# A perceiver block on eight cores: prologue with packed small loads, two load queues, roots and splits on VectorE, and ones products ahead of the first rows

## The chip, the cores and the metric

The kernel runs on all 8 cores of one Trainium2 chip. The time is that of the slowest core, in microseconds (us) of device time, and the median over runs is compared. Engines: PE is TensorE (PEld its weight loads), DVE is VectorE, ACT is ScalarE, POOL is GpSimd, SP is SyncE, which issues all loads before the change.

## The reference

The input is x (64 batches of 32 rows, 256 columns) and a context of 64 batches of 257 rows. What is computed, cut to its three steps:

```
x = x + xattn(layernorm(x), ctx, ctx)     # softmax attention, 16 heads of 16, 257 keys
x = x + attn(layernorm(x))                # feature-map attention; its key maximum runs over all rows
x = x + ffn(layernorm(x))                 # mixture attention with 8 experts, then a feed-forward part
layernorm(x) = (x - mean) / sqrt(var + 1e-5)
```

## The kernel before, in words

The function `perceive` does the first two steps, `mixture_attention` and `feed_forward` the third. Because the key maximum of the second step runs over all rows, every core computes the cross attention of all 64 batches. Rows of x go in 16 tiles of 128 (`TILES`), four batches each (`BPT`). One step of the loop (`tile_steps`) is one batch. Each engine has a list of its own, written out by hand, and semaphores order them against one another.

In float32r a matrix is split in a rounded part (hi) and a rest (lo), and a product takes three matmuls (hi hi, hi lo, lo hi). So each context batch is rounded by ACT (`round_ctx`, L532) and split by POOL (`split_ctx`, L395). TensorE projects it to keys (`project_k`, L1034, 12 matmuls in two chunks) and values (`project_v`, L1047, 12 matmuls). Key chunks are rounded by ACT (`round_k`, L545) and split by DVE (`split_k`, L719). The queries of a tile are projected by TensorE (`project_features`, L1012), copied and rounded by ACT (`copy_q` L519, `round_q` L540), split by DVE (`split_q`, L715) and spread per head with a mask by POOL (`spread`, L399: two operations for q_hi, two for q_lo). Scores are L1060, maxima L724, exponentials L558. A batch's last key is handled apart: its values are projected for all batches at once (L1235), copied by DVE (L897), stored to DRAM and read back in rows (L330, L297).

The work around the change is the prologue, the part of each list ahead of the loop:

- A small block ahead of `perceive` has DVE set `ones` (L2252); the main block starts after it.
- SP (L285 to L330) issues x's tiles 0 and 1, wk, context batch 0, ident, wq, bk, bq, head_mask, wv, ctx_last, context batches 1 to 3, x's tile 2, wo, bo_rows, bv. A ring of four slots holds context batches; batch 4 waits until batch 0 is split.
- DVE takes statistics and moments (L697, L704), splits wk (L885), normalizes tile 0 (L687) once POOL has the root, splits wv (L888), scales the q bias (L890), splits q and keys 0 and 1, copies the last key's values, and normalizes tile 1.
- POOL sets memory (L438 to L444), finds the reciprocal roots of tiles 0 and 1 by a bit guess and three Newton steps (`refine_rstd`, L370 to L391), splits context batches 0 and 1, spreads q, and splits batch 2.
- ACT rounds wk, batches 0 and 1, copies the turned rows (L503), rounds wv (L610) and batch 2, then does q and the keys.
- PE turns the normalized rows (L998), projects keys 0, q, the last key's values, keys 1 and values 0, and enters the loop with the scores of batch 0.

DVE has its own form of the root already, for the last tile of all (`refine_last`, L821 to L830), with scalar_tensor_tensor in place of pairs of POOL's operations.

## Time and profile before

| | us |
|---|---|
| median of 3 runs | 656.95 (654.62 to 675.39) |
| the profiled execution | 656.62 |
| its slowest core's span | 654.8 (cores: 652.3 to 654.8) |
| PE busy in the span | 614.9 (94%) |
| first score product | 22.18 after the span's start |

The profile is of one execution on its slowest core. Times in its timeline count from the span's first instruction. The difference between the execution's own time and the span, 1.8 us, lies around the instructions.

### The profile page before, as it was taken

To read this page: it belongs to the slowest core of one execution; us is meant where nothing else is said; L and a number is where in the kernel's file an instruction comes from. 1 tells how busy PE (TensorE), PEld (TensorE's weight loads), DVE (VectorE), ACT (ScalarE), POOL (GpSimd) and SP (SyncE) were. 2 spreads that over 40 slices of the span, in tenths; PEclk is the share of its full clock that TensorE was granted. 3 is DMA by queue.
4 is the path that set the end of the run, shared out by engine and by line. 5 is a ranking of instruction groups with operands and counts; after the bars stand their busy time and mean duration, and the time that the engine had idled before them with its cause. 6 is when DMAs were issued, how large, how long until landed. Compare 5 with 4: busy or idle time off the path is not lost. (4 is left out here: it accounts for less than half of the span.)

```text
span 654.8 us, 23570 instructions; the slowest of 8 cores (652.3 to 654.8 us)
## 1 busy us (share of the span) xinstructions
PE 614.9 (94%) x9729; PEld 557.8 (85%) x9729; DVE 472.5 (72%) x1010; ACT 390.4 (60%) x902; POOL 360.1 (55%) x565
## 2 busy tenths in 40 slices
PE   2899999999999999999999999998788899999996
PEld 2789899999999999999999999987686778888876
DVE  2557766766777668676776776768669988787866
ACT  2667677667686776776767768564452343434541
POOL 5564654654665447456666564526118686666442
PEclk9999999999999999999999999999799999999998
DMA  6252222332323221222222121000054554242000
GB/s 184 48 133 72 71 76 71 90 89 62 86 52 102 76 71 44 70 53 49 64 45 71 44 62 45 14 8 2 3 177 179 129 183 173 86 149 91 2 2 17
DMA packets 42538, 49.84 MB, mean 76 GB/s; under 512 B 24184, under 2 KB 27964, under 8 KB 42432
## 3 DMA queue, kind: packets, MB, share of 16 engines
q1 hardware_dynamic: 42432, 48.33, 26.3%
q8 instruction: 78, 1.28, 0.8%
q14 instruction: 28, 0.23, 0.1%
HBM read 45.94 MB, written 0.33 MB: 71 GB/s over the span
## 5 line engine op out<-in xcount | busy, mean ns | idle before, releaser
L558 ACT ACTIVATE xa_probs<-xa_score,xa_neg_max 128x257 f32<-128x257 f32 x256 | 107.9, 476 | 78.6 <-DVE xa_neg_max L724 78.4
L395 POOL TENSOR_TENSOR xa_ctx_lo<-xa_ctx_ring,xa_ctx_hi 128x516 fp32r<-128x516 f32 x64 | 83.0, 1298 | 96.5 <-ACT xa_ctx_hi L532 96.5
L724 DVE TENSOR_REDUCE xa_neg_max<-xa_score 128x2 f32<-128x514 f32 x128 | 87.5, 685 | 11.2 <-PE xa_score L1060 10.4
L1034 PE MATMUL xa_kbank<-xa_ctx_hi,xa_wk_hi 128*128 128x258 f32 x256 | 79.7, 311 | 1.9 <-DVE xa_kT_lo L719 1.2
L719 DVE SCALAR_TENSOR_TENSOR xa_kT_lo<-xa_kbank,xa_bk,xa_kT_hi 128x258 fp32r<-128x258 f32 x128 | 61.2, 480 | 25.9 <-ACT xa_kT_hi L545 25.9
L1034 PE MATMUL xa_kbank<-xa_ctx_hi,xa_wk_lo 128*128 128x258 f32 x256 | 72.8, 284 | 0.0
L1034 PE MATMUL xa_kbank<-xa_ctx_lo,xa_wk_hi 128*128 128x258 f32 x256 | 72.7, 284 | 0.0
L1047 PE MATMUL xa_vbank<-xa_wv_hi,xa_ctx_hi 128*128 128x256 f32 x256 | 71.9, 281 | 0.0
L1047 PE MATMUL xa_vbank<-xa_wv_hi,xa_ctx_lo 128*128 128x256 f32 x256 | 71.8, 281 | 0.0
L1047 PE MATMUL xa_vbank<-xa_wv_lo,xa_ctx_hi 128*128 128x256 f32 x256 | 71.7, 280 | 0.0
L728 DVE COPY xa_probsT<-xa_score 128x512 f32<-128x512 f32 x64 | 44.2, 691 | 31.8 <-PE xa_score L1069 31.7
L545 ACT ACTIVATE xa_kT_hi<-xa_kbank,xa_bk 128x258 fp32r<-128x258 f32 x128 | 61.8, 483 | 2.0 <-PE xa_kbank L1034 2.0
L1034 PEld LDWEIGHTS xa_kbank<-xa_ctx_hi,xa_wk_hi 128*128 128x128 f32 x256 | 48.8, 191 | 10.9 <-issue 1.6
L420 POOL TENSOR_TENSOR xa_last_part<-xa_v_last_rows,xa_probs 128x68 f32<-128x68 f32 x64 | 20.1, 313 | 65.1 <-issue 55.5
L1081 PEld LDWEIGHTS xa_vbank<-xa_v,xa_probsT 128*32 128x32 f32 x4096 | 43.1, 110 | 14.0 <-issue 9.8
L1527 POOL TENSOR_TENSOR mo_gated_o<-mo_o,mo_gate 128x512 f32<-128x512 f32 x32 | 37.0, 1156 | 32.6 <-ACT mo_o L1596 32.6
L1081 PE MATMUL xa_vbank<-xa_v,xa_probsT 128*32 128x17 f32 x4096 | 49.8, 186 | 3.1 <-ACT xa_probsT L562 3.0
L1034 PEld LDWEIGHTS xa_kbank<-xa_ctx_lo,xa_wk_hi 128*128 128x128 f32 x256 | 49.1, 192 | 0.0
L1034 PEld LDWEIGHTS xa_kbank<-xa_ctx_hi,xa_wk_lo 128*128 128x128 f32 x256 | 48.9, 191 | 0.0
L1047 PEld LDWEIGHTS xa_vbank<-xa_wv_hi,xa_ctx_hi 128*128 128x128 f32 x256 | 48.3, 189 | 0.1
L1047 PEld LDWEIGHTS xa_vbank<-xa_wv_hi,xa_ctx_lo 128*128 128x128 f32 x256 | 48.1, 188 | 0.0
L1047 PEld LDWEIGHTS xa_vbank<-xa_wv_lo,xa_ctx_hi 128*128 128x128 f32 x256 | 48.1, 188 | 0.0
(371 smaller groups left out, 1836.5 us busy)
## 6 DMA issues: line engine op xcount, KB each, us to landing
xa_ctx_ring<-in_ctxT SPq DMA_DIRECT2D x64, 258.0 KB, 3.0
mo_wv_raw<-in_mo_wv SPq DMA_DIRECT2D x16, 512.0 KB, 4.6
mo_wo_raw<-in_mo_wo SPq DMA_DIRECT2D x16, 512.0 KB, 4.8
xa_o_rows<-xa_o_part SPq DMA_DIRECT2D x248, 8.0 KB, 1.8
xa_v_last_rows<-v_last_dram SPq DMA_DIRECT2D x64, 34.0 KB
mo_wqk_raw<-in_mo_wqk SPq DMA_DIRECT2D x4, 512.0 KB, 5.9
mo_wv_raw<-in_ff_w SPq DMA_DIRECT2D x4, 512.0 KB, 3.5
x<-in_x SPq DMA_DIRECT2D x14, 128.0 KB, 2.8
```

Of the source, the lines that this page charges most:

```text
L395: nc.gpsimd.tensor_tensor(ctx_lo[:, n % CTX_PARTS], ctx_ring[:, n % BPT], ctx_hi[:, n % CTX_PARTS].bitcast(F32), ALU.subtract).then_inc(ct ...
L420: nc.gpsimd.tensor_tensor(last_part[:, n % 2], v_last_rows[:, n % BPT], probs[:, n % 2, :, KEYS - 1:KEYS].to_broadcast([P, GROUPS, VALUE_C ...
L545: nc.scalar.activation(kT_hi[:, n % 2, c], kbank[c][:, 0:KEY_COLS], ACT.Identity, bias=bk[:, c:c + 1]).then_inc(k_rounded[c], 1)
L558: nc.scalar.activation(probs[:, n % 2, gr], score[:, gr, 0:KEYS], ACT.Exp, bias=neg_max[:, gr:gr + 1]).then_inc(probs_ready, 1)
L719: nc.vector.scalar_tensor_tensor(kT_lo[:, n % 2, c], kbank[c][:, 0:KEY_COLS], bk[:, c:c + 1], kT_hi[:, n % 2, c].bitcast(F32), ALU.add, AL ...
L724: nc.vector.tensor_reduce(neg_max[:, 2 * c:2 * c + 2], score[:, 2 * c:2 * c + 2, 0:KEYS], AX_X, ALU.max, negate=True).then_inc(max_ready, 1)
L728: nc.vector.tensor_copy(probsT[:, 1], score[:, 0] if n == BATCHES - 1 else late_turned).then_inc(pT_copied[1], 1)
L1034: ins = nc.tensor.matmul(kbank[c][:, 0:KEY_COLS], w[:, d, feats], part[:, n % CTX_PARTS, d], start=(k == 0), stop=(k == 5))
L1047: ins = nc.tensor.matmul(vbank[:, c * DIM:(c + 1) * DIM], part[:, n % CTX_PARTS, d, keys], w[:, d], start=(k == 0), stop=(k == 5))
L1081: ins = nc.tensor.matmul(heads_out[rows, gr], probsT[:, gr // 2, 2 * kc + gr % 2, rows], v[:, n % 2, kc, GROUP_HEADS * gr + j], start=(kc ...
L1527: nc.gpsimd.tensor_tensor(gated_o[:, h % 2].rearrange("p (e d) -> p e d", e=EXPERTS), o[:, h].unsqueeze(1).to_broadcast([P, EXPERTS, MOE_D ...
```

## The change

- The block for `ones` is gone. DVE sets `ones` as its first instruction in the main block, with a semaphore `g.ones_set`.
- ident, bk, bq, bv and head_mask are packed on the host in one array `firsts` (128 rows of 138 numbers) and loaded by one DMA. The tiles of these names become slices of it.
- SP now issues x, context batch 0, firsts, and context batches 1 to 3. ACT issues wk, wq, wv and ctx_last, ahead of its other work.
- DVE finds the roots of tiles 0 and 1 (`refine_first`, with a helper `refine` that `refine_last` shares), splits wk and context batches 0 and 1 (`split_first_ctx`), and spreads q_lo of tile 0. The normalization of tile 1 moves into the loop's first step.
- POOL splits wv, spreads q_hi of tile 0, and waits for the spreads of q_lo ahead of the split of batch 2.
- ACT copies the turned rows ahead of rounding batch 1, and rounds batch 2 behind q.
- PE multiplies `ones` by `ones` 18 times into a bank that is overwritten later, then turns the rows, projects q, and then keys 0.

```diff
+FIRSTS = P + 3 * CH + GROUP_HEADS
...
+FIRST_PRODUCTS = 18
...
+        def spread(engine, to, part, t, c):
+            wide = [P, BPT, GROUP_HEADS, SEQ]
+            return engine.tensor_tensor(to[:, t % 2, c], part[:, c].bitcast(F32).rearrange("p (b q) -> p b q", b=BPT).unsqueeze(2).to_broadcast(wide),
+                                        head_mask[:, :].unsqueeze(1).unsqueeze(3).to_broadcast(wide), ALU.mult)
+
+        def wait_split(engine, n):
+
+            if n < EARLY:
+                engine.wait_ge(first_split, n + 1)
+            else:
+                engine.wait_ge(ctx_split, n - EARLY + 1)
...
-            sp.dma_start(wk[:, :, :], io["xa_wk"]).then_inc(wk_loaded, 16)
...
-            sp.dma_start(g.ident[:, :], io["ident"]).then_inc(q_loaded, 16)
-            sp.dma_start(wq[:, :, :], io["xa_wq"]).then_inc(q_loaded, 16)
-            for dst, src in ((bk[:, :], "xa_bk"), (bq[:, :], "xa_bq"), (head_mask[:, :], "head_mask")):
-                sp.dma_start(dst, io[src]).then_inc(q_loaded, 16)
-            sp.dma_start(wv[:, :, :], io["xa_wv"]).then_inc(wv_loaded, 16)
-            sp.dma_start(ctx_last[:, :, :], io["ctx_last"]).then_inc(wv_loaded, 16)
-            for n in range(1, BPT):
+            sp.dma_start(g.firsts[:, :], io["firsts"]).then_inc(firsts_loaded, 16)
+            load_batch(1)
+            for n in range(EARLY, BPT):
...
-            sp.dma_start(bv[:, :], io["xa_bv"]).then_inc(late_loaded, 16)
...
-            refine_rstd(0, slice(0, EARLY), slice(0, 1))
-            split_ctx(0)
-            split_ctx(1)
-            pool.wait_ge(q_loaded, 16 * 5)
+            pool.wait_ge(w_rounded, 2)
+            nc.gpsimd.tensor_tensor(wv_lo[:, :, :], wv[:, :, :], wv_hi[:, :, :].bitcast(F32), ALU.subtract).then_inc(wv_split, 1)
+            pool.wait_ge(firsts_loaded, 16)
+            pool.wait_ge(q_rounded, 1)
             for c in range(CH):
-                spread_q(0, c)
-                spread_q_lo(0, c)
+                spread(nc.gpsimd, q_heads_hi, q_hi, 0, c).then_inc(first_spread, 1)
+            pool.wait_ge(q_spread, CH)
             split_ctx(2)
...
+            for to, name, loaded in ((wk, "xa_wk", wk_loaded), (wq, "xa_wq", q_loaded), (wv, "xa_wv", wv_loaded), (ctx_last, "ctx_last", wv_loaded)):
+                nc.scalar.dma_start(to[:, :, :], io[name]).then_inc(loaded, 16)
             act.wait_ge(wk_loaded, 16)
             nc.scalar.activation(wk_hi[:, :, :], wk[:, :, :], ACT.Copy).then_inc(w_rounded, 1)
             round_ctx(0)
+            copy_turned(tile_area[1], xn_turned, 1, xnT, xnT_copied)
             round_ctx(1)
-            copy_turned(tile_area[1], xn_turned, 1, xnT, xnT_copied)
             act.wait_ge(wv_loaded, 32)
             nc.scalar.activation(wv_hi[:, :, :], wv[:, :, :], ACT.Copy).then_inc(w_rounded, 1)
-            round_ctx(2)
             act.wait_ge(bq_ready, 1)
             copy_q(0, first_q_area)
             round_q(0)
+            round_ctx(2)
             for n in range(2):
...
+            def refine(slot, kind, step):
+
+                var = g.norm_moments[:, slot, kind, 1:2]
+                v, e, p, r, first = (z[:, slot, kind:kind + 1] for z in (half_var, var_eps, product, g.norm_rstd, guess))
+                nc.vector.tensor_scalar(v, var, LN_EPS, -0.5, ALU.add, ALU.mult)
+                nc.vector.tensor_scalar(e, var, LN_EPS, None, ALU.add).then_inc(step, 1)
+                dve.wait_ge(step, 1)
+                nc.vector.tensor_scalar(first.bitcast(I32), e.bitcast(I32), -0.5, float(RSQRT_BITS), ALU.mult, ALU.add).then_inc(step, 1)
+                for k in range(NEWTON_STEPS):
+                    old = first if k == 0 else r
+                    dve.wait_ge(step, 2 * k + 2)
+                    nc.vector.scalar_tensor_tensor(p, old, v, old, ALU.mult, ALU.mult).then_inc(step, 1)
+                    dve.wait_ge(step, 2 * k + 3)
+                    nc.vector.scalar_tensor_tensor(r, p, 1.5, old, ALU.add, ALU.mult).then_inc(step, 1)
+                dve.wait_ge(step, 2 * NEWTON_STEPS + 2)
+
+            def refine_first(t):
+
+                dve.wait_ge(moments_done, 1)
+                refine(t, 0, first_steps[t])
...
+            def split_first_ctx(n):
+                dve.wait_ge(ctx_rounded, n + 1)
+                nc.vector.tensor_tensor(ctx_lo[:, n], ctx_ring[:, n], ctx_hi[:, n].bitcast(F32), ALU.subtract).then_inc(first_split, 1)
...
+            nc.vector.memset(g.ones[:, :], 1.0).then_inc(g.ones_set, 1)
             dve.wait_ge(x_loaded, 16)
             find_stats(range(EARLY), 0, 0)
             find_moments(range(EARLY), slice(0, 1), 1)
+            refine_first(0)
+            normalize(0, 0, 0, xn, xn_ready)
             dve.wait_ge(w_rounded, 1)
-            nc.vector.tensor_tensor(wk_lo[:, :, :], wk[:, :, :], wk_hi[:, :, :].bitcast(F32), ALU.subtract).then_inc(w_split, 1)
-            normalize_x(0)
-            dve.wait_ge(w_rounded, 2)
-            nc.vector.tensor_tensor(wv_lo[:, :, :], wv[:, :, :], wv_hi[:, :, :].bitcast(F32), ALU.subtract).then_inc(w_split, 1)
-            dve.wait_ge(q_loaded, 16 * 5)
+            nc.vector.tensor_tensor(wk_lo[:, :, :], wk[:, :, :], wk_hi[:, :, :].bitcast(F32), ALU.subtract).then_inc(wk_split, 1)
+            split_first_ctx(0)
+            refine_first(1)
+            dve.wait_ge(firsts_loaded, 16)
             nc.vector.tensor_scalar(bq_scaled[:, :], bq[:, :], HEAD_DIM ** -0.5, None, ALU.mult).then_inc(bq_ready, 1)
+            split_first_ctx(1)
             split_q(0)
-            for n in range(2):
-                for c in range(CH):
-                    split_k(n, c)
+            dve.wait_ge(q_split, 1)
+            for c in range(CH):
+                split_k(0, c)
+            for c in range(CH):
+                spread(nc.vector, q_heads_lo, q_lo, 0, c).then_inc(q_spread, 1)
+            for c in range(CH):
+                split_k(1, c)
...
-            normalize_x(1)
...
-                if b == 0 and t > 0 and is_tile(t + 1):
+                if b == 0 and is_tile(t + 1):
...
-            pe.wait_ge(q_loaded, 16 * 5)
+            pe.wait_ge(g.ones_set, 1)
+            for _ in range(FIRST_PRODUCTS):
+                nc.tensor.matmul(vbank[:, 0:P], g.ones[:, :], g.ones[:, :], start=True, stop=True)
+            pe.wait_ge(firsts_loaded, 16)
             turn(tile_area[1], xn, xn_ready, 1, xn_turned)
-            pe.wait_ge(w_split, 1)
+            pe.wait_ge(q_loaded, 16)
+            project_features(first_q_area, wq, xnT, xnT_copied, 1, q_projected)
+            pe.wait_ge(wk_split, 1)
             project_k(0)
-            project_features(first_q_area, wq, xnT, xnT_copied, 1, q_projected)
             pe.wait_ge(wv_loaded, 32)
             for d in range(CH):
                 ins = nc.tensor.matmul(ptrans[0:BATCH, 0:DIM], ctx_last[:, d], wv[:, d], start=(d == 0), stop=(d == CH - 1))
             ins.then_inc(last_projected, 1)
             project_k(1)
-            pe.wait_ge(w_split, 2)
+            pe.wait_ge(wv_split, 1)
...
-        ones_set = sem("ones_set")
-        with nc.Block() as block:
-            @block.vector
-            def _(dve):
-                nc.vector.memset(g.ones[:, :], 1.0).then_inc(ones_set, 1)
-                dve.wait_ge(ones_set, 1)
-
+        g.ones_set = sem("ones_set")
...
+    to["firsts"] = np.concatenate([np.eye(P), to.pop("xa_bk"), to.pop("xa_bq"), to.pop("xa_bv"), mask], 1)
```

## Rows read from the trace of the kernel before

**Rows 1.** Head of the page: span; engines' busy us, share, instructions
```profile
span 654.8 us, 23570 instructions; the slowest of 8 cores (652.3 to 654.8 us)
...
PE 614.9 (94%) x9729; PEld 557.8 (85%) x9729; DVE 472.5 (72%) x1010; ACT 390.4 (60%) x902; POOL 360.1 (55%) x565
```

**Rows 2.** Waits of PE, 22 to 448 us: us in total, times, longest
```profile
PE xa_vbank L1081 <- ACT xa_probsT L562: 3.0, 9, 0.8
...
PE xa_kbank L1034 <- POOL xa_ctx_lo L395: 0.7, 1, 0.7
```

**Rows 3.** Timeline, 0 to 7 us: start us, us, what ran [idle before <-releaser]
```profile
0.84 0.17 DVE L2252 MEMSET ones<- 128x128 f32 x1 [0.84 <-PEq L2338]
1.50 1.28 ACT L605 ACT_TABLE_LOAD   x1 [1.50 <-PEq L2249]
...
1.50 0.45 SPq L285 DMA_DIRECT2D x<-in_x  x1
...
2.01 0.45 SPq L286 DMA_DIRECT2D xa_wk<-in_xa_wk  x1
...
4.99 0.75 DVE L697 BATCH_NORM_STATS2 xa_stats<-x 128x6 f32<-128x256 f32 x2 [3.98 <-DMA x<-in_x]
...
5.78 0.25 DVE L704 BATCH_NORM_AGGREGATE norm_moments<-xa_stats 128x2 f32<-128x6 f32 x2
...
6.12 0.63 ACT L605 ACTIVATE xa_wk_hi<-xa_wk 128x512 fp32r<-128x512 f32 x1 [3.33 <-DMA xa_wk<-in_xa_wk]
```

**Rows 4.** Timeline, 10 to 13 us, the end of POOL's roots and what follows
```profile
10.67 1.34 DVE L687 TENSOR_SCALAR xa_xn<-x,norm_moments,norm_rstd 128x256 f32<-128x256 f32 x1 [3.20 <-POOL norm_rstd L391]
...
12.16 0.66 PE L998 MATMUL xa_kbank<-ident,xa_xn 128*128 128x128 f32 x2 [12.16 <-DVE xa_xn L687]
```

**Rows 5.** Timeline, 15 to 20 us, TensorE's products at two paces
```profile
15.20 1.74 PE L1012 MATMUL xa_vbank<-xa_xnT,xa_wq 128*128 128x128 f32 x8
...
16.87 1.08 PE L1235 MATMUL xa_ptrans<-xa_wv,xa_ctx_last 128*64 128x256 f32 x4
...
19.15 0.36 PE L1034 MATMUL xa_kbank<-xa_ctx_hi,xa_wk_hi 128*128 128x258 f32 x1 [1.20 <-DVE xa_kT_lo L719]
...
19.34 0.28 PE L1034 MATMUL xa_kbank<-xa_ctx_lo,xa_wk_hi 128*128 128x258 f32 x1
...
19.46 0.28 PE L1034 MATMUL xa_kbank<-xa_ctx_hi,xa_wk_lo 128*128 128x258 f32 x1
```

**Rows 6.** Stretch 3 to 5 us (last two columns: DMA share, GB/s)
```profile
3.00:5.00 2.00, 0.00 (x0) 0.00 (x0) 0.01 (x1) 0.00 (x0) 1.70 (x4) 1.00 0.90 253
```

**Rows 7.** Timeline, 448 to 452 us: the last root on DVE, beside POOL
```profile
448.22 2.03 POOL L435 TENSOR_TENSOR xa_ctx_ring<-la_v_all,la_batch_cols 128x1088 f32<-128x1088 f32 x1 [0.81 <-DVE la_v_all L784]
...
448.26 0.15 DVE L821 TENSOR_SCALAR xa_half_var<-norm_moments 128x1 f32<-128x1 f32 x1
...
448.70 1.57 DVE L828 SCALAR_TENSOR_TENSOR xa_product<-xa_guess,xa_half_var 128x1 f32<-128x1 f32 x1
...
450.49 0.22 DVE L828 SCALAR_TENSOR_TENSOR xa_product<-norm_rstd,xa_half_var 128x1 f32<-128x1 f32 x1
...
451.19 0.16 DVE L830 SCALAR_TENSOR_TENSOR norm_rstd<-xa_product,norm_rstd 128x1 f32<-128x1 f32 x1
```

**Rows 8.** Timeline, 6 to 21 us: a split, and ACT's copies
```profile
6.78 0.69 DVE L885 TENSOR_TENSOR xa_wk_lo<-xa_wk,xa_wk_hi 128x512 fp32r<-128x512 f32 x1 [0.75 <-ACT xa_wk_hi L605]
...
17.04 0.62 ACT L519 ACTIVATE xa_qT<-xa_vbank,xa_bq_scaled 128x128 f32<-128x128 f32 x2 [2.10 <-PE xa_vbank L1012]
...
18.02 0.82 ACT L545 ACTIVATE xa_kT_hi<-xa_kbank,xa_bk 128x258 fp32r<-128x258 f32 x2
```

**Rows 9.** Timeline, 22 to 24 us: the loop begins
```profile
22.10 0.51 DVE L687 TENSOR_SCALAR xa_xn<-x,norm_moments,norm_rstd 128x256 f32<-128x256 f32 x1
...
22.18 0.39 PE L1060 MATMUL xa_score<-xa_kT_hi,xa_q_heads_hi 64*128 64x258 f32 x2
...
22.43 2.59 POOL L395 TENSOR_TENSOR xa_ctx_lo<-xa_ctx_ring,xa_ctx_hi 128x516 fp32r<-128x516 f32 x2
```

76 lines of the change are left out of this document (33 added, 43 removed).

## The prediction

> **What bounds the kernel now.** I read the page's head first, then the waits of PE, then the timeline of the first 24 us, then the DMA by stretch. The page shows PE busy for 614.9 us of a span of 654.8, 94% [rows 1]. The waits from 22 to 448 us (the batch loop) show a largest group of 3.0 us in nine waits, and one of 0.7 us that stands at the loop's head [rows 2]: the loop is TensorE's own work, so whatever brings its start forward should carry through to the end, unless a batch then waits for something else. The change touches the prologue, the stretch until the first score product at 22.18 us [rows 9]. In that stretch TensorE does nothing until 12.16. It waits for the normalized rows, and these wait for POOL's Newton steps: DVE sat idle for 3.20 us before xn, and xn then took 1.34 us beside a POOL operation, against 0.51 us at 22.10 [rows 4, 9].
>
> **The block boundary.** Ones was set at 0.84 in a block of its own, and the main block's first instructions ran at 1.50 on ACT and SP [rows 3]. With the memset moved, the main block should start at 0.84: everything shifts by 0.66 us. The memset itself, 0.17 us, lies ahead of DVE's wait for x. The final wait of ACT for ones costs nothing, being met since 1.0 us.
>
> **Loads.** The SP queue loses nine issues (wk, ident, wq, bk, bq, the mask, wv, ctx_last, and bv later) and gains one, the packed small load; at 0.45 us each [rows 3] plus a gap it reaches batch 1's load some 4 us sooner. ACT issues four, about 1.9 us from 0.84 to 2.75; its table load of 1.28 us follows, until 4.05, which wk's landing hides. If the table load stands first, wk is issued at 2.12 instead.
> When does x land? Before, issue to landing was 3.49 us (1.50 to 4.99), and wk, issued 0.51 us later, landed at 6.12 [rows 3]. If x is undisturbed it lands at 4.33. At worst it lands when both are through: 6.12 - 0.66 = 5.46. The engines were 90% busy at 253 GB/s while these loads ran [rows 6], so two queues can't both have the full rate; I take 5.1, towards the upper end.
> The Trainium skill ("DMA: Bandwidth & Descriptors", section "Issuing engines are not separate DMA queues") says that loads started by different engines interleave on the same 16 DMA engines and that only issue time is saved. By that rule x would land with wk, at 5.46, and the sum below would be 0.36 us worse; by the row of an undisturbed x it would be 0.77 us better.
> Later loads: 256 KB at 253 GB/s are 1.0 us, so 2.5 us of x's 3.49 don't depend on size. x, wk, batch 0 and wq are 1,026 KB, or 4.1 us of transfer: landed by about 7.4; the packed load, behind some 1,160 KB, by 7.9. TensorE needs it at 8.5, a margin of 0.6 us.
>
> **VectorE's chain, which becomes the critical one.** From x to the moments took 1.04 us (4.99 to 6.03) [rows 3]: 6.15. One root on DVE took from 448.26 to 451.35, 3.09 us, but its first scalar_tensor_tensor took 1.57 us where the same operation later took 0.22; it ended with POOL's two-input operation (448.22 to 450.25) [rows 7]. Without it a root is 3.09 - 1.35 = 1.74 us. POOL is done with its memsets before 6.15, so the first root is clear: 7.9, and xn (0.51) at 8.4, where it was 12.01. TensorE thus starts real work 3.6 us earlier. Then wk_lo, 0.69 [rows 8], to 9.1; batch 0's split, of the same size, to 9.8; the second root, 1.74, to 11.55; the bias, 0.15 like DVE's other tensor_scalar of a column or two [rows 7], to 11.7. ACT's copy of q waits for that bias, though TensorE will have its q projection done by about 10.3 (8.4, about 1.0 for the turn and ACT's copy, eight passes at 0.109): the second root is what is late next.
> POOL's new wv_lo costs some 1.3 us (one of the two splits in 2.59 us [rows 9]) and starts when wv is rounded, which I put at 11.1, in the second root or just behind it. A hit costs up to 1.35 us, a miss nothing; I put in half the likely 0.9: the bias at 12.15.
> The Trainium skill ("GPSIMD Engine Reference", section "1. Specifications") says that GpSimd's SBUF interfaces are shared with VectorE and contend with VectorE instructions that have two SBUF inputs. It speaks against the change, which puts such instructions on DVE beside POOL; the 1.57 against 0.22 us agrees. By it a hit in the root is certain whenever the two overlap, and the sum would be 0.45 us worse.
>
> **From q to the loop.** ACT's two copies and the rounding of q took 0.98 us (17.04 to 18.02) [rows 8]: 13.15. The rounding of batch 2, now ahead of the keys, adds 0.63 (like wk's [rows 3]): 13.8. The first key chunk is rounded in 0.41 [rows 8]: 14.2. DVE splits it in about 0.45, an estimate from ACT's 0.41: 14.65. By then DVE's batch 1 split and the split of q are done, even if POOL holds the former until 12.5. TensorE's products for keys 1 and values 0 took 3.03 us, 19.15 to 22.18 [rows 5, 9]: the loop starts at 17.7, 4.5 us sooner.
> The spreads are divided: POOL's two of q_hi, which wait for 13.15, and DVE's two of q_lo, behind the first key splits, from 15.1 to about 16.5 (0.7 each as wk_lo; 1.3 each at worst, 17.7). POOL's new wait for both holds the splits of batches 2 and 3 behind it; at 16.5 the first is done at 17.8, and TensorE wants it at 18.65, after the scores. Before, it wanted it at 23.16 and had it at 23.82: the one wait of 0.66 us [rows 2]. So 0.66 us goes too. The moved normalization of tile 1 (0.51) lands in the loop on DVE after the maxima, with a whole batch to spare; the other new waits are met long before.
>
> **The ones products.** 18 products of 128 columns are 36 passes (four gave x8 before). Before, eight passes took 1.74 us, 0.218 each, at the 1.2 GHz level; the four longer ones from 16.87 took 0.27 each, and key products came 0.12 us apart (19.34, 19.46), the 2.4 GHz level [rows 5]. TensorE had worked without a break since 12.16 when the fast pace came. Starting at 1.05, the 36 passes take 7.8 us and end at 8.9 if all go at the slow pace; if the pace rises after as much work as then, 14 of them go at the fast one and the end is at 7.3. Rows come at 8.4, so the cost is 0 to 0.5 us, I take 0. The gain is that q and keys 0 run at half the time, but the sum has these behind DVE's second root, not in front: warm products make the 10.3 possible and are worth little more. If the pace stayed slow, keys 1 and values 0 would cost up to 2.4 us more.
>
> **Sum.** 4.5 + 0.66 = 5.15 us off the profiled execution's 656.62 (span 654.8 and 1.8 around it) gives 651.5. The runs shown have a median of 656.95, 0.3 above it, and their lowest is 654.62. A measurement of this kernel tells about 2% from no change, 13 us, so the gain is far inside that.
>
> **The rivals.**
> (a) DVE and POOL hit each other at every turn: a full 1.35 in the root, 1.3 in batch 1's split if it then holds q's, and 0.6 in each spread of q_lo so that batch 2's split is late by 1: net 2.6 worse, 654.1. For it: 1.57 against 0.22, and 1.34 against 0.51. Against: POOL has only three operations there. Chance 0.17.
> (b) The ones products don't bring TensorE to its fast level, or it falls back in the gaps: 2.4 worse, 653.9. Against: after 1.2 us of idleness at 17.95 the products came 0.12 apart. 0.07.
> (c) The loop isn't free to move: some early batch waits for loads or rows that don't come sooner, and the 5.15 are given back: 656.6. Against: rows 2. 0.10.
> (d) Slower: the two queues share the engines so that x doesn't get through ahead, but only with the 2.7 MB of the whole prologue. At 253 GB/s these take 10.7 us, with 2.5 of fixed time and the start at 0.84 x would land at 14.0, 8.9 us after my 5.1, and the time would be 651.5 + 8.9 = 660.4. It decides from a landing later than 5.1 + 5.15 = 10.25. Against: wk, behind x in one queue, landed after 4.1 us. 0.03.
>
> **How the numbers follow.** The forecast has 0.63, its own range 649.5 to 653 (x at 4.33 or 5.46, no hit or a full one). The range over the cases is 648.5 to 656.6: it holds (a) and (b) and the near part of (c), and about 1 us by which runs differ. Faster by over 2% would need 13 us where TensorE's idle time in the prologue is 13.4 in all (12.16 and 1.20 [rows 4, 5]): 0.01. Slower by over 2% would take more than (d): 0.02. Within 2%: 0.97.
>
> **What would show it.** Right: the main block at 0.84; x landing at 4.3 to 5.5; xn ready by 8.4 with no idle for POOL; ACT's q copy waiting for DVE at 12; the first score at 17.7; no POOL wait before keys 2; products 0.12 apart from the q projection on. Wrong: a first score later than 19.5, or one before 16; a first score near 17.7 with an unchanged end, which would make (c) true; the pace 0.218 after 9 us.

## The result, and the profile after

The changed kernel has a median of 654.85 us (653.56 to 710.98, 22 runs), the kernel before 656.12 (654.62 to 675.39, 22 runs) in the same session; the ratio is 0.9982, interval 0.9975 to 0.9989. That is 1.3 us gained, where 5.15 were forecast. The ratio leaves out a few executions in a slow state, up to 710.98 us, in which the cores of one or both dies show a lower granted clock. The profiled execution took 654.42 us, 2.2 less than the one before.

The head of the page after, with the span and TensorE's busy time, to be set against [rows 1]:

```profile
span 652.6 us, 23635 instructions; the slowest of 8 cores (648.8 to 652.6 us)
...
PE 622.2 (95%) x9765; PEld 564.5 (86%) x9765; DVE 478.7 (73%) x1031; ACT 391.5 (60%) x902; POOL 355.0 (54%) x547
```

The 7.3 us more of busy PE are mostly the ones products. The slowest core is 1.0 us or more behind all the others. From the list of cores:

```profile
core: us from the first to the last instruction, mean granted TensorE clock
core 0: 648.8 us, clock 0.996
...
core 4: 649.6 us, clock 0.995
core 5: 651.6 us, clock 0.991
core 6: 652.6 us, clock 0.987
core 7: 649.5 us, clock 0.994
```

The timeline of core 6, 0 to 21 us (start, duration, what ran, idle time before and its releaser):

```profile
0.74 0.43 ACTq L611 DMA_DIRECT2D xa_wk<-in_xa_wk  x1
...
0.75 0.45 SPq L300 DMA_DIRECT2D x<-in_x  x1
0.84 0.17 DVE L903 MEMSET ones<- 128x128 f32 x1 [0.84 <-PEq L2367]
...
1.06 5.68 PE L1260 MATMUL xa_vbank<-ones 128*128 128x128 f32 x36 [1.06 <-DVE ones L903]
...
4.91 0.63 ACT L613 ACTIVATE xa_wk_hi<-xa_wk 128x512 fp32r<-128x512 f32 x1 [0.70 <-DMA xa_wk<-in_xa_wk]
...
6.51 0.75 DVE L706 BATCH_NORM_STATS2 xa_stats<-x 128x6 f32<-128x256 f32 x2 [5.50 <-DMA x<-in_x]
...
9.36 0.41 DVE L696 TENSOR_SCALAR xa_xn<-x,norm_moments,norm_rstd 128x256 f32<-128x256 f32 x1
...
10.48 0.44 PE L1026 MATMUL xa_kbank<-firsts,xa_xn 128*128 128x128 f32 x2 [3.74 <-DMA firsts<-in_firsts]
...
11.49 2.05 PE L1040 MATMUL xa_vbank<-xa_xnT,xa_wq 128*128 128x128 f32 x8 [0.56 <-ACT xa_xnT L507]
...
12.03 0.16 DVE L835 SCALAR_TENSOR_TENSOR norm_rstd<-xa_product,norm_rstd 128x1 f32<-128x1 f32 x1
...
12.46 1.27 POOL L450 TENSOR_TENSOR xa_wv_lo<-xa_wv,xa_wv_hi 128x512 fp32r<-128x512 f32 x1 [8.52 <-ACT xa_wv_hi L618]
12.48 1.27 DVE L835 SCALAR_TENSOR_TENSOR norm_rstd<-xa_product,norm_rstd 128x1 f32<-128x1 f32 x1
...
13.98 0.63 ACT L523 ACTIVATE xa_qT<-xa_vbank,xa_bq_scaled 128x128 f32<-128x128 f32 x2 [1.60 <-DVE xa_bq_scaled L914]
...
16.04 1.86 PE L1269 MATMUL xa_ptrans<-xa_wv,xa_ctx_last 128*64 128x256 f32 x4
16.05 1.09 DVE L728 SCALAR_TENSOR_TENSOR xa_kT_lo<-xa_kbank,firsts,xa_kT_hi 128x258 fp32r<-128x258 f32 x2 [0.53 <-ACT xa_kT_hi L551]
...
17.83 0.39 PE L1062 MATMUL xa_kbank<-xa_ctx_hi,xa_wk_hi 128*128 128x258 f32 x1
...
20.90 0.39 PE L1090 MATMUL xa_score<-xa_kT_hi,xa_q_heads_hi 64*128 64x258 f32 x2
```

Read against [rows 3, 4, 9]: the block starts 0.75 earlier, but x lands at 6.51 where it was at 4.99, with wk now ahead of it. POOL's root is gone, so xn is ready at 9.77 instead of 12.01. TensorE's turn (its transposing of the normalized rows, the products of `firsts` and `xa_xn`) then waits for the packed load until 10.48. The last step of the second root takes 1.27 us beside POOL's wv_lo, where the step before took 0.16. The first score stands at 20.90 instead of 22.18.

The same core in stretches. The columns are: the stretch, its length, busy us and instructions of PE, PEld, DVE, ACT and POOL, the granted clock, the DMA share, GB/s.

```profile
8.00:10.50 2.50, 0.02 (x1) 0.02 (x1) 2.27 (x9) 0.63 (x1) 0.00 (x0) 1.00 1.00 279
10.50:12.00 1.50, 0.94 (x4) 0.73 (x5) 1.35 (x7) 1.04 (x3) 0.00 (x0) 0.61 1.07 336
12.00:16.00 4.00, 4.00 (x20) 3.81 (x18) 2.84 (x6) 2.31 (x6) 2.06 (x2) 0.50 0.53 117
16.00:18.00 2.00, 2.00 (x6) 0.92 (x6) 1.83 (x4) 0.48 (x1) 1.45 (x2) 0.58 0.00 0
18.00:22.00 4.00, 4.00 (x37) 3.73 (x38) 2.32 (x5) 1.95 (x4) 1.30 (x1) 1.00 0.02 4
```

After 3.74 us of idleness TensorE works at 0.50, the 1.2 GHz level, until about 17. By the timeline, the key splits it wants next are begun at 16.05 and the first is ready by about 16.5 (one chunk takes some 0.5). Keys 1 start at 17.83, because the four products for the last key, 1.86 us instead of the 1.08 of [rows 5], are in front. So the slow pace costs this core about 1.3 us.

Core 4 of the same execution:

```profile
4.84 0.75 DVE L706 BATCH_NORM_STATS2 xa_stats<-x 128x6 f32<-128x256 f32 x2 [3.83 <-DMA x<-in_x]
...
7.70 0.41 DVE L696 TENSOR_SCALAR xa_xn<-x,norm_moments,norm_rstd 128x256 f32<-128x256 f32 x1
9.58 0.44 PE L1026 MATMUL xa_kbank<-firsts,xa_xn 128*128 128x128 f32 x2 [1.89 <-DMA firsts<-in_firsts]
...
10.58 1.13 PE L1040 MATMUL xa_vbank<-xa_xnT,xa_wq 128*128 128x128 f32 x8 [0.56 <-ACT xa_xnT L507]
...
14.66 0.35 PE L1062 MATMUL xa_kbank<-xa_ctx_hi,xa_wk_hi 128*128 128x258 f32 x1 [0.50 <-DVE xa_kT_lo L728]
...
17.68 0.39 PE L1090 MATMUL xa_score<-xa_kT_hi,xa_q_heads_hi 64*128 64x258 f32 x2
```

Here x lands early, POOL misses the root, the pace stays fast, and the first score comes at 17.68: the forecast's 17.7. So the forecast describes three cores (0, 4 and 7 start at 17.7 to 18.0) and misses the other five. Four of them start later than 19.5, which the prediction named as a sign of being wrong. A table from the eight timelines (us; the fourth column is the time that the projection of q takes, 2.05 at the slow pace):

| core | x lands | turn | q projection takes | first score |
|---|---|---|---|---|
| 0 | 4.55 | 9.41 | 1.13 | 18.02 |
| 1 | 6.67 | 10.21 | 2.05 | 19.85 |
| 2 | 6.62 | 11.36 | 2.05 | 20.46 |
| 3 | 4.67 | 9.61 | 2.05 | 18.67 |
| 4 | 4.84 | 9.58 | 1.13 | 17.68 |
| 5 | 6.77 | 10.46 | 1.13 | 19.86 |
| 6 | 6.51 | 10.48 | 2.05 | 20.90 |
| 7 | 4.68 | 9.05 | 1.13 | 17.75 |

Before, x landed at 4.75 to 4.99 on all eight, and the first scores stood at 21.8 to 23.1 (median 22.2). After, their median is 19.26, 3.0 us earlier, and the latest only 2.2 earlier than the latest before. The medians of the cores' spans are 653.2 and 650.6.

The stall at keys 2 [rows 2] is gone. From 16 to 448 us the waits of PE now begin like this:

```profile
PE xa_vbank L1111 <- ACT xa_probsT L568: 2.7, 9, 0.4
PE xa_kbank L1181 <- DVE xa_o_part L754: 0.9, 1, 0.9
```

No wait for a batch's ctx_lo is among them. From the first score to the first batch's head sum (`o_sum`) the median core took 6.94 us before and 6.24 after: that is the stall. Below this is called the first batch's time.

### The profile page after: what moved, and what is told of

The parts are those of the page before. It is cut to its first block and busy times, and to the rows that moved or that the text cites. A ratio compares the mean times of both kernels' runs of the same rounds, so it can differ in the third digit from the quotient of the medians.

```text
span 652.6 us, 23635 instructions; the slowest of 8 cores (648.8 to 652.6 us)
## 1 busy us (share of the span) xinstructions
PE 622.2 (95%) x9765; PEld 564.5 (86%) x9765; DVE 478.7 (73%) x1031; ACT 391.5 (60%) x902; POOL 355.0 (54%) x547
## 5 line engine op out<-in xcount | busy, mean ns | idle before, releaser
L404 POOL TENSOR_TENSOR xa_ctx_lo<-xa_ctx_ring,xa_ctx_hi 128x516 fp32r<-128x516 f32 x62 | 80.4, 1297 | 96.3 <-ACT xa_ctx_hi L536 95.0
L733 DVE TENSOR_REDUCE xa_neg_max<-xa_score 128x2 f32<-128x514 f32 x128 | 87.5, 684 | 11.8 <-PE xa_score L1090 11.6
L728 DVE SCALAR_TENSOR_TENSOR xa_kT_lo<-xa_kbank,firsts,xa_kT_hi 128x258 fp32r<-128x258 f32 x128 | 61.3, 479 | 23.4 <-ACT xa_kT_hi L551 23.3
L551 ACT ACTIVATE xa_kT_hi<-xa_kbank,firsts 128x258 fp32r<-128x258 f32 x128 | 62.0, 484 | 2.7 <-PE xa_kbank L1062 2.7
```

Of the source, the lines that this page charges most:

```text
L404: nc.gpsimd.tensor_tensor(ctx_lo[:, n % CTX_PARTS], ctx_ring[:, n % BPT], ctx_hi[:, n % CTX_PARTS].bitcast(F32), ALU.subtract).then_inc(ct ...
L551: nc.scalar.activation(kT_hi[:, n % 2, c], kbank[c][:, 0:KEY_COLS], ACT.Identity, bias=bk[:, c:c + 1]).then_inc(k_rounded[c], 1)
L728: nc.vector.scalar_tensor_tensor(kT_lo[:, n % 2, c], kbank[c][:, 0:KEY_COLS], bk[:, c:c + 1], kT_hi[:, n % 2, c].bitcast(F32), ALU.add, AL ...
L733: nc.vector.tensor_reduce(neg_max[:, 2 * c:2 * c + 2], score[:, 2 * c:2 * c + 2, 0:KEYS], AX_X, ALU.max, negate=True).then_inc(max_ready, 1)
```

## The experiments

Every ratio is to the kernel before on the same chip. The first three groups ran on chips that grant the TensorE of most cores only 0.81 to 0.83 from 480 us on. That adds about 13 us to every kernel there, the kernel before included. The changed kernel itself measured 0.9982, 0.9955 and 0.999 on three chips, so ratios are compared only within a group. The changed kernel stands beside the others in the third and fourth group alone. "Start" below is the first score, median and latest of the eight cores. As a yardstick, the changed kernel's own start was 18.45 to 19.26 with a latest of 20.56 to 20.90 in its three profiled executions. Nothing computed differs in any of them: only order, queues, placement and the number of ones products, whose results are overwritten.

### First group: what delays the start

**The packed load earlier.** It moves from third to second on SP.

```diff
+            sp.dma_start(g.firsts[:, :], io["firsts"]).then_inc(firsts_loaded, 16)
             load_batch(0)
-            sp.dma_start(g.firsts[:, :], io["firsts"]).then_inc(firsts_loaded, 16)
```

> The packed small load is issued second on the SP queue, ahead of context batch 0. Theory L (late packed load: on every core TensorE's first turn waits for it, at 9.05 to 11.36 us, up to 2.1 us after xn is ready): it lands by about 7 us on every core, the first turn starts when xn is ready (7.8 on the four cores where x landed at 4.6 to 4.8, about 9.8 on the other four), the first score comes about 1 us earlier, and the time falls by 0.5 to 1.5 us against the changed kernel, to a ratio of 0.996 to 0.998 of before. Rival B (bandwidth: whatever is moved up pushes another needed load back; batch 0 then lands 0.3 us later and the second root still holds q's bias): the turn comes earlier, but the first score stays within 0.3 us of the changed kernel's on most cores, ratio 0.998.

Ratio 0.9986 (0.9976 to 0.9996); start 20.26, latest 21.74. The turn now follows xn at once, at 7.7 to 8.2 on the cores where x was early (again four of eight). But context batch 0 lands at 9.1 to 11.6 (7.4 to 9.0 in the profile after), and the second root and the keys move back with it; on three cores TensorE then falls to the slow pace in keys 1 or values 0. One late load was traded for another.

**One queue.** All loads go on SP again: x, wk, batch 0, the packed load, wq, wv, ctx_last, the rest.

```diff
+            sp.dma_start(wk[:, :, :], io["xa_wk"]).then_inc(wk_loaded, 16)
             load_batch(0)
             sp.dma_start(g.firsts[:, :], io["firsts"]).then_inc(firsts_loaded, 16)
+            for to, name, loaded in ((wq, "xa_wq", q_loaded), (wv, "xa_wv", wv_loaded), (ctx_last, "ctx_last", wv_loaded)):
+                sp.dma_start(to[:, :, :], io[name]).then_inc(loaded, 16)
```

> All loads are issued by SP again (x, wk, batch 0, packed load, wq, wv, ctx_last, batches 1 to 3), everything else as in the changed kernel. Theory Q (with two queues x shares the engines with ACT's four loads and lands at 6.5 to 6.8 us on cores 1, 2, 5 and 6, against 4.75 to 4.99 before on every core): x lands at 4.1 to 4.4 on all eight cores, the packed load by about 7.5, xn is ready at 7.3, the slowest core's first score comes at about 18 instead of 20.9, and the time falls by 1 to 2.5 us against the changed kernel, ratio 0.994 to 0.997. Rival (issue time rules: wq and wv come later by SP's 0.45 us per issue and the whole set is no faster): x early but q's projection waits for wq, first score at 19 to 20, ratio 0.998 to 0.999.

Ratio 0.9956 (0.9942 to 0.997); start 18.49, latest 19.47. x lands at 3.50 to 4.02 on all eight cores and the turns start at 7.5 to 8.4. Two queues had cost up to 3 us of x. What is left is seen on core 7:

```profile
11.84 1.08 PE L1270 MATMUL xa_ptrans<-xa_wv,xa_ctx_last 128*64 128x256 f32 x4
14.93 0.40 PE L1063 MATMUL xa_kbank<-xa_ctx_hi,xa_wk_hi 128*128 128x258 f32 x1 [2.01 <-DVE xa_kT_lo L729]
15.12 0.42 PE L1063 MATMUL xa_kbank<-xa_ctx_lo,xa_wk_hi 128*128 128x258 f32 x1
15.34 0.42 PE L1063 MATMUL xa_kbank<-xa_ctx_hi,xa_wk_lo 128*128 128x258 f32 x1
```

TensorE waits 2.01 us for the first key splits and then works at 0.22 us a product instead of the 0.12 of [rows 5]: the clock of 16 to 18 us is 0.50 there. The same happens on cores 2, 3 and 5, in keys 1 or in the values behind them, and costs them some 1.5 us.

**More ones products**, 44 instead of 18, to bridge the idle time up to the turn.

```diff
-FIRST_PRODUCTS = 18
+FIRST_PRODUCTS = 44
```

> 44 ones products in place of 18, which end near 11 us instead of 6.7 to 8.2. Theory C (in the idle 1.5 to 5 us between the ones products and the late packed load TensorE falls back to its 1.2 GHz level on four of eight cores, where q's projection took 2.05 us against 1.13 and keys 0 went at 0.215 us a product against 0.12): all cores show 1.13 for the q projection and 0.12 for keys 0, granted clock 1.00 up to 24 us; the first score of cores 1, 2, 3, 6 comes 1 to 1.5 us earlier, the other cores stay or lose up to 1.5 us because the turn now waits for the products; ratio 0.997 to 0.998. Rival (the pace doesn't matter since DVE's chain sets q): first scores within 0.3 us of the changed kernel's on all cores that are not held by the products, ratio 0.998 to 0.999.

Ratio 0.9972 (0.996 to 0.9984); start 20.75, latest 21.77. They end at 12.6 to 14.0, later than the 11 expected: of their 88 passes 14 to 28 go at the slow pace, 0.21 us each, and the others at 0.11. The q projection takes 1.13 us on all cores and nothing is won, since the turn waits for the products. This compares the pace with the delay, not the pace alone.

**The second root behind the copy of the last key's values**, still ahead of the loop.

```diff
             split_first_ctx(0)
-            refine_first(1)
             dve.wait_ge(firsts_loaded, 16)
...
+            refine_first(1)
```

> DVE's second root moves behind the copy of the last key's values, just ahead of the loop. Theory D (the second root, 1.8 us and 2.9 us where POOL's split of wv hit it, holds q's bias and with it the copy and rounding of q): ACT's copy of q starts when q is projected, about 11.6 on fast-load cores and 13.2 on the slow ones, 0 to 1.3 us sooner; the first score 0.3 to 1.3 us earlier; ratio 0.997 to 0.998. Rival (something else is late right behind it, such as wv's rounding or keys 0 at the slow pace): ACT's q copy waits for TensorE or for wv instead and the first score moves under 0.3 us; or the root in front of the first maxima costs at the loop's head what it saved; ratio 0.998 or above.

Ratio 0.9964 (0.9952 to 0.9977); start 18.38, latest 19.88. The bias is out of the second root's way (9.1 to 11.6 instead of 10.9 to 14.1), and the start is a little earlier than the yardstick. But in the timeline of its core 6 the root holds up the maxima of batch 0, and POOL's split of a batch hits it there too:

```profile
18.04 0.13 DVE L826 TENSOR_SCALAR xa_half_var<-norm_moments 128x1 f32<-128x1 f32 x1
...
19.19 1.30 POOL L404 TENSOR_TENSOR xa_ctx_lo<-xa_ctx_ring,xa_ctx_hi 128x516 fp32r<-128x516 f32 x1 [0.82 <-ACT xa_ctx_hi L536]
...
19.36 1.15 DVE L833 SCALAR_TENSOR_TENSOR xa_product<-norm_rstd,xa_half_var 128x1 f32<-128x1 f32 x1
20.54 0.16 DVE L835 SCALAR_TENSOR_TENSOR norm_rstd<-xa_product,norm_rstd 128x1 f32<-128x1 f32 x1
20.74 1.29 DVE L733 TENSOR_REDUCE xa_neg_max<-xa_score 128x2 f32<-128x514 f32 x2
```

The first batch's time is 7.77 instead of 6.24: 1.53 us are given back.

### Second group: products, block, combinations

**No ones products** (`FIRST_PRODUCTS = 0`).

> No ones products at all; everything else as in the changed kernel. Theory C (the products are worth the slow pace of q's projection and keys 0 on those cores that keep the fast pace through the wait for the packed load, about half of them; 0.9 us on q's projection and 1.2 us on keys 0): all cores show about 2.05 for the q projection and 0.215 us a key product, first scores on the best cores move from 17.7 to about 19 and on the worst stay near 20.9, so the time of the slowest core rises by 0 to 0.5 us against the changed kernel, ratio 0.998 to 0.999. Rival (the products hold nothing and the slowest core is cold anyway): the same ratio as the changed kernel, 0.998, and best cores unchanged.

Ratio 0.996 (0.9945 to 0.9975); start 19.46, latest 20.86. The q projection takes 2.05 us on all cores, and the start is near the yardstick. Nothing that the products buy shows here; no run of the changed kernel stands beside it in this group.

**Ones in a block of its own again.**

```diff
-            nc.vector.memset(g.ones[:, :], 1.0).then_inc(g.ones_set, 1)
...
+        with nc.Block() as block:
+            @block.vector
+            def _(dve):
+                nc.vector.memset(g.ones[:, :], 1.0).then_inc(g.ones_set, 1)
+                dve.wait_ge(g.ones_set, 1)
```

> Ones set in a block of its own again, everything else as in the changed kernel. Theory (the whole prologue starts 0.66 to 0.75 us later and nothing absorbs it): first loads issued at 1.50 in place of 0.75, first scores about 0.7 us later on each kind of core, time up by 0.7 us, ratio 0.999 to 1.000 of before. Rival (the start is hidden behind the loads' traffic, which all eight cores share): less than 0.3 us, ratio 0.998.

Ratio 0.9968 (0.9951 to 0.9985); start 19.64, latest 21.79. It should be 0.7 us (0.001) above its neighbours. It lies 0.0008 above the kernel without products, and the intervals overlap: the time doesn't resolve it. The profile does, by the issue at 0.75 after against 1.50 before.

**One queue and the late root together.**

> One queue and the second root behind the copy of the last key's values together. If the causes add (0.44% for one queue, 0.36% for the later root, against 0.18% for the changed kernel): 0.994. Theory D says that in the one-queue kernel the second root was over by 9.8 to 10.7 while ACT's copy of q waited for wv's rounding at 11.7, so the late root adds nothing to one queue: ratio 0.995 to 0.996, first scores as with one queue (17.3 to 19.5).

Ratio 0.9957 (0.9941 to 0.9972); start 17.86, latest 19.81; the first batch's time again 7.77. The late root gives back what the start gains. The pace falls in keys 1 or the values on three cores (1, 4 and 5).

**As before, with batch 2's rounding behind the first keys and eight ones products ahead of keys 1**, to keep TensorE's pace.

```diff
+            for c in range(CH):
+                round_k(0, c)
             round_ctx(2)
...
+            for _ in range(8):
+                nc.tensor.matmul(score[:, 0, 0:P], g.ones[:, :], g.ones[:, :], start=True, stop=True)
             project_k(1)
```

> As the run before, with eight more ones products in the gap before keys 1 and batch 2 rounded behind the first keys. Theory G (with one queue TensorE idles 2.0 us before keys 1, and on cores 2, 3 and 7 then ran keys 1 at 0.215 us a product, granted clock 0.50, which cost 1.3 to 1.9 us on the slowest cores): granted clock 1.00 on all cores up to the loop, first score at 16.6 to 17.5 on every core, ratio 0.992 to 0.994. Rival (filling doesn't hold the pace, or the slowest core is set later than the prologue): ratio as the run before, 0.995 to 0.996.

Ratio 0.995 (0.9934 to 0.9967); start 17.38, latest 18.31. No core falls to the slow pace ahead of the loop any more. The latest start gains 1.5 us, and the latest sixth head sum 1.1 (57.74 from 58.83). The first batch's time is 8.02, as the root still stands ahead of it. The ratios don't tell the two apart.

### Third group: where the root goes

**The changed kernel itself.**

> The changed kernel itself, as the measure for the other runs of this chip. If the causes found so far are a matter of the kernel and not of one execution, again about half the cores get x at 6.4 us or later and the others at 4.3 to 5.0, and the packed load holds the first turn on all cores with an early x; the first score has a median of 19 to 20 and a maximum of 20.5 to 21.5. Ratio 0.997 to 0.9985. If the split by cores was an accident of one execution, x lands at 4.3 to 5 on at least seven cores and the ratio is 0.993 to 0.995.

Ratio 0.9955 (0.9941 to 0.9968); start 18.45, latest 20.56. Again x is late on four cores (1, 2, 5 and 6, at 6.45 to 7.51).

**The second root inside the loop**, in step 0 behind the maxima, with one queue and the eight filling products of the second group's last run.

```diff
+                if n == 0:
+                    refine_first(1)
```

> As the run with eight more ones products in the gap (one queue, batch 2 rounded behind the first keys), but with the second root inside the loop's first step, behind the maxima, instead of ahead of the loop. Theory H (a root of 1.8 us ahead of the first maxima cost the 1.5 us by which the first head sum came later after the first score, 7.8 to 8.0 us against 6.24): the head sum comes 6.2 to 6.4 us after the first score, the sixth 37.6 to 37.8, and the ratio is 0.992 to 0.994. Rival (the loop's head waits for the loads behind the copy of the last key's values, la_proj above all, and takes the 1.5 us as an idle of ACT): ACT waits 1 to 2 us for la_proj, the sixth head sum comes 38.5 or more after the first score, ratio 0.995.

Ratio 0.9934 (0.9921 to 0.9948); start 17.39, latest 18.09; the first batch's time is back at 6.24. Inside the loop the root stands where DVE has time. The latest sixth head sum is 56.07 against 58.30 of the changed kernel beside it, 2.2 us, of which the medians of the runs show 1.1 (665.37 against 666.51).

**q copied and rounded ahead of batch 1 and wv**, POOL's spreads ahead of its wv split, and four fill products.

```diff
             copy_turned(tile_area[1], xn_turned, 1, xnT, xnT_copied)
+            act.wait_ge(bq_ready, 1)
+            copy_q(0, first_q_area)
+            round_q(0)
             round_ctx(1)
```

> As e10, and ACT copies and rounds q right behind the turned rows, ahead of batch 1 and wv; POOL spreads q_hi ahead of splitting wv; four ones products in the gap in place of eight. Theory W (with one queue q is projected by about 10, but its copy stood behind the rounding of wv, whose load lands at 10.8 to 12.2 us): q is copied at 9.8 to 10.5 in place of 11.4 to 12.9, the first score comes 0.5 to 1.2 us earlier, at 16.2 to 17.2, ratio 0.991 to 0.993. Rival (the late loads of batch 1, wv and the last keys set the first score by themselves, through keys 1 and values 0): the first score stays within 0.3 us of e10's.

Ratio 0.994 (0.9927 to 0.9952); start 17.41, latest 17.61. q is copied at 9.8 to 10.3 instead of 11.4 to 12.6, and the median start doesn't move. On its core 4 the values wait for POOL's split of wv:

```profile
11.01 2.69 POOL L285 TENSOR_TENSOR xa_q_heads_hi<-xa_q_hi,firsts 128x512 fp32r<-128x512 f32 x2 [7.07 <-ACT xa_q_hi L549]
...
13.66 1.72 POOL L457 TENSOR_TENSOR xa_wv_lo<-xa_wv,xa_wv_hi 128x512 fp32r<-128x512 f32 x1
...
15.44 0.39 PE L1078 MATMUL xa_vbank<-xa_wv_hi,xa_ctx_hi 128*128 128x256 f32 x1 [0.37 <-POOL xa_wv_lo L457]
```

Keys 1 start 0.9 us sooner than on core 4 of the run before (13.39 for 14.27), and wv is rounded by 12.4. But this run's own edit puts POOL's two spreads, 2.69 us, ahead of the split of wv, and that takes back what q's early copy gained. So the run doesn't show that late loads set the start, as its rival had it.

**One queue, no ones products.**

> One queue and no ones products. Theory C (products are worth the slow pace of q's projection and keys 0): q's projection 2.05 us in place of 1.13 to 1.16 on all cores, keys 0 at 0.215 us a product, but the first score is set by wv's late rounding and q behind it (11.7 to 12.5), so it comes 0 to 1 us later than in the one-queue kernel (median 18.5): ratio 0.996 to 0.997. Rival (TensorE, not idle between its first real work and the loop, reaches the fast pace in keys 1 on its own and keeps it, while the ones products let it fall back): first scores no later than with one queue, ratio 0.995 to 0.996.

Ratio 0.9939 (0.9926 to 0.9951); start 18.00, latest 18.35. Beside it stand 0.9934 with products, root and fill together, and 0.9955 for the changed kernel; the queue with the products but without the rest was not run on this chip, so the times don't weigh the products alone. Every core projects q at the slow pace (2.05 us), yet the starts lie within 1.2 us, and core 4's products are back at 0.12 us by keys 1, with only 0.15 of idleness ahead of them. No core is slow in keys 1 here, where the two runs of one queue with products have four cores of eight (start 18.49, latest 19.47, above) and two of eight (18.28 and 19.95, in the fourth group) that fall back in a wait of about 2 us. That is the run's rival: the products end TensorE's early work sooner and so leave the wait in which its pace falls. It is read from profiles of different chips, at a time when all of them grant the full clock.

### Fourth group, on a chip with the full clock: placement and the end

The loop itself is slower after the change. From the 8th to the 62nd head sum the median core took 356.36 us before and 357.03 after, with the same instructions. The small tiles' places in SBUF moved with the packing.

**The changed kernel itself.**

> The changed kernel once more, as the measure for the three others on this chip. Its ratio was 0.9982 where it was first measured and 0.9955 in another session; x early on four cores and late on four in both profiles. If the scatter is that of the start (which cores get x late), this run lies between them, 0.9955 to 0.998, with x late on three to five cores.

Ratio 0.999 (0.9976 to 1.0004); start 18.98, latest 20.69. Its spans are 649.3 to 651.8 on seven cores and 655.4 on core 4. At 458 us core 4 was not the last; its key maximum came at 458.2, core 1's at 458.3. Its stretches, then those of core 3:

```profile
457.00:470.00 13.00, 7.78 (x225) 6.36 (x225) 9.34 (x23) 7.49 (x14) 1.63 (x3) 1.00 0.01 2
470.00:483.00 13.00, 10.43 (x57) 8.75 (x56) 4.53 (x17) 4.84 (x10) 0.00 (x0) 0.74 0.11 32
...
457.00:470.00 13.00, 8.87 (x215) 7.33 (x214) 8.60 (x20) 7.76 (x15) 0.00 (x0) 0.87 0.01 3
470.00:483.00 13.00, 11.35 (x86) 10.72 (x87) 7.78 (x24) 7.40 (x15) 0.67 (x1) 1.00 0.61 205
```

From the key maximum over all rows (`k_max`) to the split of the mixture's input (`mo_x_lo`) core 4 spent 24.6 us and the others 20.4 to 21.4. On all cores but core 4 the clock is 0.87 in the first of the two stretches and full in the second; core 4's is full in the first and 0.74 in the second. Before, that part took 20.4 to 21.6 on every core of the one profiled execution.

**The packed tile padded**, so that every later tile lies where it lay before.

```diff
-        self.firsts, self.ones = sb("firsts", [P, FIRSTS]), sb("ones", [P, P])
+        self.firsts, self.ones = sb("firsts", [P, 2 * P]), sb("ones", [P, P])
...
+        spare_bq, bq_scaled, spare_bk = sb("xa_spare_bq", [P, CH]), sb("xa_bq_scaled", [P, CH]), sb("xa_spare_bk", [P, CH])
```

> The changed kernel with its tiles back at their old places: the packed small tile is padded to 1,024 bytes a row and unused tiles stand where the old small ones stood, so that all other tiles lie exactly 512 bytes behind their old place. Theory P (the loop runs 0.2% slower in the changed kernels, 357.0 us from the eighth to the 62nd head sum against 356.4, with 1.551 against 1.54 us for keys and 1.423 against 1.415 for values per batch, because operands lie elsewhere in SBUF): this stretch takes 356.4 again and the time falls by 0.6 us against the changed kernel. Rival (placement doesn't matter; the 0.6 us is the difference between chips or executions, or comes from the other order of the loop's start): 357.0 again, no difference.

The stretch from the 8th to the 62nd head sum is 356.38, against 357.08 for the unpadded kernel beside it: the 0.7 us are placement. The ratio, 0.9988 (0.9979 to 0.9998), doesn't differ from the unpadded 0.999; in the profiled execution the start was late (19.45, latest 21.42), so whether the 0.7 us reach the end isn't shown.

**One queue, repeated here.**

> One queue, nothing else, now beside the changed kernel on the same chip. Theory Q (x lands late, at 6.4 to 7.5 us, on about half the cores with two queues, and the slowest core's loop starts 1.4 us later than with one): sixth head sum at most 57.1 against 58.3 us, the time 0.5 to 1.5 us below the changed kernel's. Rival (the slowest core at the end isn't the one that started last, so the spread of the starts is lost in the later stages' own): under 0.3 us.

Ratio 0.997 (0.9958 to 0.9982), medians 654.57 against 656.23 for the changed kernel: 1.7 us for the queue alone, with intervals that overlap a little. Start 18.28, latest 19.95; x lands at 3.48 to 4.45.

**The kernel with q early, without any ones products.**

> As e9 (one queue, second root inside the loop, q copied early) but with no ones products at all, neither at the start nor in the gap. Theory C (products buy the fast pace for q's projection and keys 0): q's projection 2.05 us, keys 0 at 0.215 a product, first score at 17.8 to 18.5 against 17.4, 0.4 to 1.0 us more than e9. Rival (loads of wv and batch 1 set the first score whatever the pace): first score within 0.3 us of e9's 17.4, and the ratio within 0.0005 of e9's 0.994.

Ratio 0.9944 (0.9931 to 0.9957), 652.98 us, where the changed kernel has 656.23 on this chip: 3.3 us better. Its start is 18.83, 1.4 later than with products on the other chip and later than the 18.5 expected, but even (latest 19.17). Its ratio equals the 0.994 there, but the changed kernel's own ratios on the two chips are 0.0035 apart, so that doesn't show that the products are worth nothing; and it differs from the one-queue kernel in more than the products.

What one queue changes is seen in the core spans of all executions that the ratios of this chip use. Each execution gives the median and the slowest of its eight cores; the means of these:

| kernel | executions | median core | slowest core |
|---|---|---|---|
| before | 28 | 653.3 | 654.8 |
| changed | 12 | 651.0 | 654.4 |
| one queue | 11 | 650.9 | 652.8 |
| q early, no ones products | 4 | 649.9 | 651.0 |

The change brings the median core 2.3 us and the slowest 0.4. One queue does nothing for the median core and brings the slowest 1.7.

## Why the prediction was right or wrong

The sign and the range held; the size failed. It forecast 5.15 us and got 1.27. Two steps carry most of the miss: x's landing, taken as one number for all cores, and the step from one core's start to the time of the slowest core.

- **Block boundary, 0.66:** right (0.75); loads are issued at 0.74 to 0.75.
- **x lands at 5.1:** wrong, and this is the first step that failed. I shared out the bandwidth evenly and bounded the landing by 5.46. On four cores it was 4.55 to 4.84, on four 6.51 to 6.77. One queue gave 3.48 to 4.45 beside the changed kernel, and with it 1.7 us of time; the largest single part of the miss that a run took back. The Trainium skill ("DMA: Bandwidth & Descriptors", section "Issuing engines are not separate DMA queues") has loads of different engines interleave on the same 16 DMA engines and save issue time only; on the four late cores the direction agrees with this, and their 6.51 or more is later than the 5.46 I took from it.
- **Packed load by 7.9, a margin of 0.6:** wrong. It lands at 9.05 or later on every core, and the turn waits for it by 0.1 to 1.5 us. Moving the load ahead only makes batch 0 late.
- **Roots on DVE, 1.74 each unhit:** right (7.58 to 9.33). xn came 2 to 4 us sooner.
- **Half a hit in the second root:** mis-sized as an average. It is whole on three cores where x is late and POOL splits wv meanwhile, and absent on the others. On cores 1 and 6 it falls on the root's last step (1.25 and 1.27 against 0.16). On core 5 the root is clear, and it falls on the scaling of q's bias right behind, 1.18 for 0.17:

```profile
12.80 1.29 POOL L450 TENSOR_TENSOR xa_wv_lo<-xa_wv,xa_wv_hi 128x512 fp32r<-128x512 f32 x1 [8.86 <-ACT xa_wv_hi L618]
...
12.93 1.18 DVE L914 TENSOR_SCALAR xa_bq_scaled<-firsts 128x2 f32<-128x2 f32 x1
```

The slowest core gets it all. The Trainium skill ("GPSIMD Engine Reference", section "1. Specifications") has GpSimd contend with VectorE's instructions that have two SBUF inputs or run in a 2-port mode. The root's steps have two inputs and agree; the bias scaling has one, so the two-input rule that the prediction drew on doesn't explain it, and no view here shows in which mode it ran.

- **The ones products keep the fast pace:** wrong. They end at 6.7 to 8.2 us, and four of eight cores are back at the 1.2 GHz level when they project q. How long TensorE was idle ahead of the turn doesn't sort them: 1.45, 3.34, 3.74 and 3.93 us on those four, 1.21 to 2.62 on the others. The cost is small where DVE sets the start and about 1.3 us on core 6. "Worth little" fits: the run without them starts like the changed kernel.
- **From q to the loop:** the sum gave keys 1 at 14.65, and core 4 has 14.66. That it fits is luck, as two misses cancel: the bias was ready at 11.18 instead of 12.15, but q's copy stood behind the late loads of batch 1 and wv until 11.99.
- **ctx_lo stall, 0.66:** right, 6.24 for 6.94.
- **"The loop is TensorE's own work, so its start carries through":** right for the loop, short by two things. The time is the slowest core's, and a sum for one core became a spread of 3.2 us (1.3 before); by the table of the fourth group the slowest core keeps 0.4 of the median core's 2.3. And the new tile places make the loop 0.7 us slower, which the forecast had at nothing.

On core 6 the start is 3.2 us after the forecast's 17.7. Of these, 1.4 are x's (6.51 for 5.1) and about 1.3 the pace; the rest, some 0.5, is what the full hit has above the half in the sum (1.11 for 0.45, partly covered).

Where the 5.15 went, by medians over the cores and then the slowest:

| point | before | after | gain |
|---|---|---|---|
| first score | 22.21 | 19.26 | 2.95 |
| sixth head sum | 60.96 | 57.23 | 3.73 |
| end of the loop (last maxima begin) | 437.8 | 434.7 | 3.1 |
| span, median core | 653.2 | 650.6 | 2.6 |
| span, slowest core | 654.8 | 652.6 | 2.2 |
| median of 22 runs | 656.12 | 654.85 | 1.27 |

So 1.4 us of the 5.15 never came in the prologue of the median core, 0.7 went to the slower loop, 0.5 after it, 0.4 to the slowest core being further out, and 0.9 lie between one profiled execution and the runs.

The rivals: (a), DVE and POOL hitting each other, came true once on each of three cores, in the root or right behind it; (b), the pace, on four; (c) foresaw that the start's gain is given back, but by late loads, and what gave some back was a slower loop; (d)'s mechanism, x held up by the second queue, is the main one at work, at a sixth of its price (1.4 of 8.9).

Two things stay open. After the loop single cores lose 1 to 4 us near 470 us at a lower granted clock, and this may be what hides part of the gain in the runs' median; that is argued from a few profiles, not shown. And why x is overtaken on about half the cores in each profile, and not always the same ones, wasn't found.

## What to carry to other kernels

Count a prologue on the slowest core: a transfer or a collision that goes well on three cores of eight gives those cores time and the kernel nothing. Loads that are wanted in an order are safest in one queue in that order; here a second queue let the less urgent ones overtake. A short operation moved off an idle engine costs nothing only if it stands where its new engine waits anyway: here, the second root cost 1.5 us just ahead of the loop and nothing one step inside it.

## What the runs showed of the hardware

- With two queues, x (256 KB, first in its own) landed at 4.3 to 5.2 us on half the cores and at 6.4 to 7.6 on the other half in seven profiles, and not always on the same cores; in the padded kernel's one core had 5.96 and four 6.6 to 6.9, and where ones had its own block all landings were about 0.8 later. With one queue it landed at 3.5 to 4.7 on all cores of eight profiles.
- A DVE operation on one or two columns took 1.15 to 1.35 us beside a POOL operation with two inputs, in place of 0.16 to 0.22, also one with a single input (1.18, the bias scaling). It ended within 0.03 us of POOL's operation.
- TensorE returned to the 1.2 GHz level after waits of 1.45 us (core 3 of the changed kernel), 3.74 us (its core 6) and 2.01 us (core 7 with one queue), but worked on at full clock after 2.62 us (core 5 of the changed kernel) and 2.26 us (core 4 with one queue).
- The new places of tiles in SBUF changed 54 batches of the loop from 356.4 us to 357.0 to 357.3 in every profile of a kernel with the packed tile, and padding took it back to 356.4. What about a place makes the difference is open.
